# Moving the first targets' turn and the query's bias product behind the last key and value projections

**Trace summary.** One profiled execution on the slowest core, in us unless ns is written; L12 is line 12 of the kernel. 1 busy time (PEld: TensorE's weight loads), 2 busy tenths in 40 slices (PEclk: granted clock), 3 DMA queues, 4 the chain that ended last, 5 costly groups with the idle time before them and its releaser, 6 DMA issues.

```text
span 362.7 us, 5249 instructions
## 1 busy us (share of the span) xinstructions
PE 322.1 (89%) x1622; PEld 271.6 (75%) x1622; DVE 287.5 (79%) x678; ACT 170.3 (47%) x407; POOL 222.2 (61%) x287
## 2 busy tenths in 40 slices
PE   2899997528579599999999999999999999999983
PEld 1598886416467488888888888888888888888873
DVE  5986889299999997899999989998999768824010
ACT  3999954610423456254726543571633434424210
POOL 6674117777777777777777777777776777201000
PEclk9999999986998789999999999999999999999999
DMA  7996969797798567668776886774565657101001
GB/s 224 309 239 229 234 209 341 201 268 235 197 246 197 173 151 221 160 180 204 210 189 156 229 198 202 180 225 118 153 192 150 172 138 228 39 2 58 2 29 33
DMA packets 29878, 64.58 MB, mean 178 GB/s; under 512 B 4491, under 2 KB 15015, under 8 KB 29848
## 3 DMA queue, kind: packets, MB, share of 16 engines
q0 software_dynamic: 16416, 48.22, 50.6%
q1 hardware_dynamic: 13408, 15.99, 13.1%
q10 hardware_dynamic: 24, 0.01, 0.0%
HBM read 72.63 MB, written 6.29 MB: 218 GB/s over the span
## 4 chain that ended last, share of the span: by engine, by line
PE 60%; DVE 26%; issue 5%; ACT 2%; POOL 2%; DMA 2%; DVEq 0%; POOLq 0%; ACTq 0%
PE wide L1513 14%; PE lines L1469 13%; PE turned L1527 11%; DVE logits L1112 6%; DVE near L1101 5%; PE lines L1344 4%; PE turned L1345 4%; PE turned L1490 3%; PE turned L1487 3%; DVE values L1130 2%; PE small L1391 2%; DVE top L944 1%; DVE left L948 1%; PE turned L1529 1%; POOL near L540 1%
## 5 line engine op out<-in xcount | busy, mean ns | idle before, releaser
L540 POOL DMA_INDIRECT near<-kv_saved,index x160 | 161.8, 1011 | 51.8 <-issue 49.7
L1469 PE MATMUL lines<-values,ident 128*128 128x264 f32 x320 | 76.7, 396 | 8.8 <-DVE values L1130 7.5
L1469 PEld LDWEIGHTS lines<-values,ident 128*128 128x128 f32 x320 | 61.8, 196 | 20.2 <-issue 9.5
L1513 PE MATMUL wide<-yT,w 128*128 128x256 f32 x256 | 60.8, 388 | 0.0
L1527 PE MATMUL turned<-w,hidden 128*128 128x256 f32 x256 | 58.4, 381 | 1.4 <-DVE result L1153 1.4
L1101 DVE TENSOR_TENSOR near<-near,lines 128x2560 f32<-128x2560 f32 x16 | 45.0, 2814 | 13.1 <-DMA near<-kv_saved,index 13.1
L1527 PEld LDWEIGHTS turned<-w,hidden 128*128 128x128 f32 x256 | 47.6, 190 | 8.8 <-DVE result L1153 2.9
L1513 PEld LDWEIGHTS wide<-yT,w 128*128 128x128 f32 x256 | 48.8, 195 | 6.3
L1130 DVE TENSOR_TENSOR values<-near,small 128x2816 f32<-128x2816 f32 x16 | 49.4, 3085 | 3.1 <-ACT small L716 3.1
L1112 DVE TENSOR_REDUCE logits<-near 128x88 f32<-128x2816 f32 x16 | 49.3, 3080 | 0.0
L729 ACT ACTIVATE context<-lines,sums_inverse 128x32 f32<-128x32 f32 x128 | 24.6, 308 | 36.0 <-DVE sums_inverse L1137 36.0
(11 more groups left out here) (148 smaller groups left out, 506.3 us busy)
## 6 DMA issues: line engine op xcount, KB each, us to landing
adjacency<-in_adj POOLq DMA_DIRECT2D x16, 512.0 KB, 7.1
kv_saved<-kv_out SPq DMA_DIRECT2D x3, 1024.0 KB, 6.0
near<-kv_saved,index POOLq DMA_INDIRECT x160, 3.7
ht<-in_L_gnn_h_target SPq DMA_DIRECT2D x4, 512.0 KB, 18.3
w<-in_L_gnn_W SPq DMA_DIRECT2D x2, 1024.0 KB, 8.0
xr<-in_x SPq DMA_DIRECT2D x8, 256.0 KB, 4.4
out<-result SPq DMA_DIRECT2D x8, 256.0 KB, 3.3
xs<-in_x SPq DMA_DIRECT2D x3, 512.0 KB, 6.6
```

What stands on the lines that cost most here:

```text
L540: pool.indirect_dma_start(out=near[:, n % RING, s, :], out_offset=None, in_=kv_saved, in_offset=bass.IndirectOffsetOnAxis(ap=ids.bitcast(U ...
L1469: pe.matmul(acc, ident[:], values[:, s, :], start=(s == 0), stop=False)
L1513: mm = pe.matmul(wide[:, f % 2, half * 2 * P:(half + 1) * 2 * P], w1[:, d, fs], yT[:, e % 2, d, :], start=(d == 0), stop=(d == DC - 1))
```

**Timings so far.**

- time, median of 3: 364.88 us
- the profiled execution's time, and its span: 364.5 us, 362.7 us
- busy: PE, VectorE, ScalarE, GpSimd: 322.1, 287.5, 170.3, 222.2 us
- gathers of neighbour rows (L540), 160 of them: 161.8 us busy, 51.8 us idle ahead of them, 49.7 of that "issue"
- VectorE scoring (L1101), first start: 71.31 us, after 7.24 us idle for gathered rows
- first weighted sum on PE (L1469), start: 83.24 us, after 7.50 us idle
- granted clock of PE, mean; slice from 81.6 to 90.7 us: 0.97; 0.6

**Task.**

```python
h = max(layernorm(x), 0)
hs = layer_norm(h, ln1_scale, ln1_bias)          # sources
ht = layer_norm(h_target, ln1_scale, ln1_bias)   # targets
q = (ht @ Wq + bq).reshape(T, H, HD) / sqrt(HD)
k = (hs @ Wk + bk).reshape(S, H, HD)
v = (hs @ Wv + bv).reshape(S, H, HD)
logits = einsum('thd,shd->hts', q, k)            # masked by adj
ctx = einsum('hts,shd->thd', softmax(logits), v).reshape(T, D)
ht = ht + ctx @ Wo + bo
ht = layer_norm(ht, ln2_scale, ln2_bias)
out = x + ht + gelu(ht @ W1) @ W2
```

**Change tried.** PE runs `turn_target(0)` and `project_bias()` after all four tiles of the last chunk instead of after the first two. VectorE takes the last tile's keys right after the third's, and only then does the fourth targets' statistics and the bias row, in that order.

```diff
@@ VectorE
             keys_out(3, [2])
+            keys_out(3, [3])
+            norm_target(3)
             make_bias()
-            norm_target(3)
-            keys_out(3, [3])
             take_offsets(0)
@@ TensorE
             project(2, [1, 2, 3])
-            project(3, [0, 1])
+            project(3, [0, 1, 2, 3])
             turn_target(0)
             project_bias()
-            project(3, [2, 3])
             make_offsets(0)
```

**Forecast.** The prediction took the first gather, waiting for the last store and GpSimd's roots, and then GpSimd's nearly unbroken gathers to set the end. Sum: 364.9 less 1.1 for the earlier gather, 363.8 us, range 362.2 to 365.5.

**Outcome.** The kernel needs nearly the same time, 0.29% less.

The kernel after takes 363.92 us (median of 42 runs) against 364.88 us before (median of 42). The ratio is 0.9971, 95% interval 0.9961 to 0.9982: about 1.06 us faster by the ratio, within the 0.5% that the prediction calls the same.

The account below looks back on a forecast made before the run.

Parts of the forecast that it names:

- the 0.5% that the prediction calls the same: Whole kernel's time: chances 0.64 within 0.5%, 0.28 faster by over 0.5%, 0.08 slower by over 0.5%.
- The landing of the last store: Last store of key and value rows: 3.1 us from issue to landing, so near 52.8 instead of 54.3 us.
- the reason why an early start reaches the end: GpSimd gathers almost without a break to near the end, so the end moves about as much as the first gather.
- the possible gain from PE's clock: Before the first weighted sum: less PE idle time could spare some stretch at granted clock 0.6, another 1 to 2 us.
- half a microsecond of the 1.74 us of work: PE before tiles 14 and 15: tile 14 starts near 45.5 instead of 45.99, PE idling about 1.1 us instead.
- the store is issued 1.45 us earlier: VectorE takes tile 15's keys at about 49.1 instead of 50.57, so the last store goes out some 1.45 us earlier.
- The roots' part: GpSimd before the first gather: roots start 0.8 us later, end about 53.3 and come last; gather about 1.1 us earlier.
- The strongest way to the other side: Before the first gather: the 2.73 us are GpSimd's own preparation, the gather follows the later roots, time 365.7 us.
- the queries and later target turns: On PE: about 1.2 us later, but with slack before the first gathered rows are scored at 71.3.

Follow-up runs that it names:

- VectorE's half alone: Kernel before with only VectorE reordered: last keys before the fourth targets' statistics, then the bias row; PE's order unchanged. 363.70 us against 364.74, ratio 0.9970.
- the two kernels with the adjacency loads moved: Kernel before, adjacency loads of tiles 6 and 7 issued after the last-store wait, before the first gather (365.25 us), or before that wait (365.13); before 364.47.
- the statistics early: Kernel after, with the fourth targets' statistics moved before the last chunk's third key on VectorE: 363.23 us against 364.74 for the kernel before, ratio 0.9948.

**Why the prediction was right, and where its steps missed.**

The forecast was 363.8 us, 1.1 us less than before, as the likeliest case; measured were 363.92 us, 0.96 us less by medians and 1.06 by the ratio. The main cause is that the last keys leave PSUM earlier, so that their store is issued earlier and the first gather of neighbour rows starts at 54.25 instead of 55.31 us. The first scoring, in which VectorE first uses gathered rows, moves by 0.78 us with it, and the end follows. The landing of the last store, the reason why an early start reaches the end, and the possible gain from PE's clock missed, in ways that hardly changed the sum. That the sum came within 0.2 us of the measured time is partly luck: the gather moved by the forecast 1.1 us, but the first scoring by less, and the interval of the time reaches 0.4 us to either side.

- **That PE gets back only half a microsecond of the 1.74 us of work taken away in front of the last tiles (14 and 15), since VectorE takes tile 12's keys only at 44.96.** Right: PE waits 1.08 us for them, tile 14 starts 0.50 us earlier and tile 15's last matmuls 0.40 us.
- **That VectorE takes the last keys at about 49.1 instead of 50.57 and the store is issued 1.45 us earlier.** Nearly: keys at 49.32 and the store issued at 49.83 instead of 51.08, both 1.25 us earlier. Most of that is VectorE's order, not PE's. With VectorE's reordering alone the last keys came at 49.70, 0.87 us earlier; the first gather started 0.68 us earlier and the kernel took 363.70 us against 364.74. With PE's reordering alone the last keys stood behind a bias row that VectorE waited 2.91 us for; the gather started 2.23 us later and the kernel took 367.07 us.
- **That GpSimd's roots (of the last targets' variances), 0.8 us later, now come last and hold the gather, while the store lands near 52.8.** The roots' part held, the store's landing was mis-sized. The gather does follow the roots, which started 0.99 us later (51.62); making the bias row first, which delays the roots alone, brought the gather to 55.61 and the time to 364.93 us against 364.74, no gain. But the store lands near 53.1, 3.3 us after its issue at 49.83, only some 0.2 us ahead of the roots' last instruction at 53.37 and not half a microsecond. The median of 3.1 us that the prediction took for it mixes two stores, of 3.0 and 3.3 us, and this one was issued 0.2 us later than forecast. Taking the roots out of the way showed how close it is: GpSimd's wait still ended at 53.38, since the store took 3.7 us in that execution, and the gather started at 54.21, 0.04 us before that of the kernel after. The store's 0.5 MB at the 393 GB/s that moved from 52 to 53 us in the kernel before are an estimated 1.3 us, so some 2 us of its 3.3 are not data. The Trainium skill, "DMA: Bandwidth & Descriptors", section "Anatomy of one DMA — SWDGE (gpsimd) path", puts most of a fixed cost of about 2.0 us down to waiting until the last byte is confirmed in the target memory. That section treats transfers issued by GpSimd, and this store is issued by SyncE; the trace agrees in size and doesn't show the receipt itself.
- **The strongest way to the other side: the 2.73 us before the first gather are GpSimd's own preparation, and the time is 365.7 us.** It didn't come true: with an earlier store they fell to 0.47 us, and where a load stood in the gather's place behind the same wait, the profile named the store for its 2.48 us.
- **That a start 1.1 us earlier reaches the end in full because GpSimd gathers almost without a break.** The sum held, the reason didn't. Two adjacency loads moved out of the first gathers' way into GpSimd's idle time made the second round's gathers start 0.73 us earlier, and the kernel took 365.13 us against 364.47, slower instead of 1.2 us faster. GpSimd lost its head start in a wait for VectorE, 1.88 us instead of 0.61, and went on at 115.46 us as in the kernel before; what had moved late was the first scoring, by 0.68 us. Behind the first scoring the chain of waits of the kernel before runs over VectorE until about 123 us and from there mostly over PE, which is busy 119.15 of 120 us from 140 to 260. The table of busy time by stage, the kernel before and then the kernel after (us, busy time with counts for PE, weight loads, VectorE, ScalarE, GpSimd, then granted clock, DMA share, GB/s):

```profile
140.00:260.00 120.00, 119.15 (x627) 101.47 (x627) 112.11 (x234) 59.93 (x151) 92.42 (x104) 1.00 0.71 188
```

```profile
140.00:260.00 120.00, 119.05 (x627) 101.33 (x626) 112.19 (x234) 59.94 (x150) 92.74 (x104) 1.00 0.71 187
```

  GpSimd is busy 92 of 120 us there, and most of the rest, 23.7 us, is the 0.30 us between its gathers, so it is nearly full too, as the prediction said. But it keeps step with VectorE, for whose results it waits now and then; in the kernel after that wait near 115 us ended 0.71 us earlier (114.75), with VectorE. So the runs speak for an early start being kept because VectorE and then PE have little slack, and against GpSimd's gathers alone setting the pace; which engine would hold the rest with the others freed wasn't tried.
- **That a shorter idle time of PE before the first weighted sum could spare a stretch at a low clock and bring 1 to 2 us more.** It didn't come. The idle time fell from 7.50 to 3.41 us, but the sum's 20 matmuls took 7.16 us against 7.23, and the granted clock from 72 to 84 us was 0.76 before and 0.72 after (both mixtures of full speed, 2.4 GHz, and half, 1.2 GHz). From the first scoring to the last part of the thirteenth round's weighted sum it took 210.42 us before and 210.54 after. The Trainium skill, "TensorE: Matmul & The Clock Gate", section "Part 1: The HAM clock gate (the "warmup" mystery)", says that the clock follows how busy PE has recently been. The runs fit that loosely: with VectorE's half alone PE idled 1.29 us there, the granted clock from 72 to 84 us was 0.86, and the weighted sum's 20 matmuls took 4.69 us instead of 7.23. But the next sum then took 6.30 us, against 4.69 in the kernel before, with a granted clock of 0.82 against 0.86 from 84 to 100 us:

```profile
82.86 4.69 PE L1469 MATMUL lines<-values,ident 128*128 128x264 f32 x20 [1.29 <-DVE values L1130]
97.83 6.30 PE L1469 MATMUL lines<-values,ident 128*128 128x264 f32 x20
114.21 4.69 PE L1469 MATMUL lines<-values,ident 128*128 128x264 f32 x20
```

  The third sum started 31.35 us after the first, in the kernel before 31.15: the slow stretch had only come a round later. Up to the thirteenth round it took 210.07 us, 0.35 us less than in the kernel before. That can't be put down to the shorter idle time, since the two kernels with the adjacency loads moved had PE idle for 6.96 and 6.97 us there and took 209.98 and 209.97 us. Whether PE's half brings any time stays open: VectorE's half alone and the whole change have ratios of 0.9970 and 0.9971.
- **That the queries and later target turns, 1.2 us later on PE, have slack.** Right in effect: they came later still (turn of the second targets at 58.21 instead of 55.53 us, 2.68 us), since PE also idled 1.18 us for the bias row, and nothing in front of the first scoring waited for them: VectorE still idled 4.03 us for gathered rows there, instead of 7.24.

**What to carry to other kernels.**

When an engine's order is changed so that a product comes sooner, look at what its consumer does in between: here the consumer's own order (statistics and a bias row in front of a ready tile) held most of the gain, and the producer's change alone cost 2.3 us. When a wait has two sources, work out both arrivals; moving one in front of the other is worth only the distance to the second. An early start is worth what the engines without slack keep of it, so follow the chain of waits behind the start, and look at what an engine that seems to run without a break waits for now and then.

**What was not expected of the hardware.**

- The last store of 0.5 MB took 3.1 to 3.7 us to land in the eight profiled executions, with 2 MB of weight loads issued right behind it on the same queue each time. The place of its issue doesn't set that: issued at 49.64 it took 3.7 us, at 49.83 3.3 and at 53.54, in the kernel with PE's reordering alone, 3.1. What does wasn't tried.
- An idle time labelled "issue" (2.73 us before the first gather, 4.18 with the statistics early) was for the most part, 1.90 and 3.35 us, a wait for a store. The label means that the profile shows no releaser, not that the engine was at work.
- Two adjacency loads of 0.6 us each, issued in GpSimd's idle time, came with a first scoring 0.68 us later though the first gather started 0.21 us earlier. That their traffic held up the gathered rows is likely and not isolated; if so, idle time of the issuing engine isn't free where its transfers go ahead of those that matter.
